# A 512-step recurrence on eight cores: loads spread over the steps, stores joined, filler bursts left out

### What is the reference?

```python
def step(S, inp):
    k_t, v_t, q_t, d_t = inp
    kn = k_t / (jnp.linalg.norm(k_t, axis=-1, keepdims=True) + EPS_NORM)
    qn = q_t / (jnp.linalg.norm(q_t, axis=-1, keepdims=True) + EPS_NORM)
    retrieved = jnp.einsum('bhnv,bhn->bhv', S, kn)
    delta = v_t - retrieved
    S = jnp.tanh(d_t[..., None, None] * S + kn[..., None] * delta[..., None, :])
    Sq = jnp.einsum('bhnv,bhn->bhv', S, qn)
    out = Sq * (Sq * jax.nn.sigmoid(Sq))
    return (S, out)
```

### What does the change do?

Part loads and row loads each wait until one more step of the chunk has been done (steps 3 to 10 for the eight part loads, 11 to 14 for the four row loads). Stores go out once per 16 steps, four of double size, from an `sq_out` of double size. The 16 fillers in front of every 64th step are gone; those of 128 columns stay.

```diff
-    BUSY, BURST, EVERY = 128, 16, 64
+    BUSY = 128
-    PACE = 4
+    FIRST = 3
-        sq_out = sb("rc_sq_out", [P, 2, GROUP // TWO, HH, RV])
+        sq_out = sb("rc_sq_out", [P, 2, TC // TWO, HH, RV])
...
-        def load_parts(eng, c):
+        def load_parts(eng, c, paced=False):
 
             s, t0 = c % 2, c * TC
             for b in range(B):
                 for a in range(PARTS):
+                    if paced:
+                        eng.wait_ge(arg_ps[0], (c - 2) * TC + FIRST + b * (PARTS + 1) + a)
                     eng.dma_start(k_lean[b][a * AROWS:(a + 1) * AROWS, s, :, :].rearrange("r t n -> r (t n)"),
...
+                if paced:
+                    eng.wait_ge(arg_ps[0], (c - 2) * TC + FIRST + b * (PARTS + 1) + PARTS)
                 eng.dma_start(v_lean[b][:, s, :, :].rearrange("r t v -> r (t v)"),
...
-            def store(g):
-                sp.wait_ge(sq_copied, g + 1)
+            def store(c):
+                sp.wait_ge(sq_copied, (c + 1) * PER)
...
-                        sp.dma_start(sq_d[b, odd, :, g * GROUP // TWO:(g + 1) * GROUP // TWO, :, :],
-                                     sq_out[at:at + RH, g % 2, :, :, :]).then_inc(sq_stored[g % 2], 16)
+                        sp.dma_start(sq_d[b, odd, :, c * TC // TWO:(c + 1) * TC // TWO, :, :],
+                                     sq_out[at:at + RH, c % 2, :, :, :]).then_inc(sq_stored[c % 2], 16)
...
             for c in range(CHUNKS):
-                for g in range(TC // GROUP):
-                    if c > 0:
-                        store((c - 1) * (TC // GROUP) + g)
+                if c > 0:
+                    store(c - 1)
                 if c + 2 < CHUNKS:
                     sp.wait_ge(blk_ready, prepared(c))
-                    load_parts(sp, c + 2)
+                    load_parts(sp, c + 2, paced=True)
                 if c + 3 < CHUNKS:
                     sp.wait_ge(lean_ready, prepared(c + 1))
                     for j in range(J):
 
-                        sp.wait_ge(arg_ps[0], c * TC + PACE * j + 1)
+                        sp.wait_ge(arg_ps[0], c * TC + FIRST + B * (PARTS + 1) + j)
                         load_rows(sp, c + 3, (j,))
...
                 if t % TC in begun and t > 0:
                     pe.wait_ge(m_ready, prepared(t // TC) - len(begun) + begun.index(t % TC) + 1)
-                if t % EVERY == 0 and t > 0:
-                    keep_busy(nc, ps[:, SPARE, :], zeros, BURST)
```

More of the change, by code:

```diff
@@ L1587, in recurrence @@
     CHUNKS, GROUPS = T // TC, T // GROUP
-    AROWS = PARTS * RH
+    AROWS, PER = PARTS * RH, TC // GROUP
     SQ0, SPARE = 4, 6
-    BUSY, BURST, EVERY = 128, 16, 64
+    BUSY = 128
     RING = 4
@@ L1624, in recurrence @@
         block = ctx.enter_context(nc.Block())
-        ROW_LD, PARTS_LD = J * 16, B * (PARTS + 1) * 16
+        ROW_LD, PARTS_LD, STORES = J * 16, B * (PARTS + 1) * 16, B * TWO
         def last_step(c):
@@ L1663, in store @@
                         at = RN * (TWO * b + odd)
-                        sp.dma_start(sq_d[b, odd, :, g * GROUP // TWO:(g + 1) * GROUP // TWO, :, :],
-                                     sq_out[at:at + RH, g % 2, :, :, :]).then_inc(sq_stored[g % 2], 16)
+                        sp.dma_start(sq_d[b, odd, :, c * TC // TWO:(c + 1) * TC // TWO, :, :],
+                                     sq_out[at:at + RH, c % 2, :, :, :]).then_inc(sq_stored[c % 2], 16)
             def take_back(tb):
                 for s in range(2):
-                    sp.wait_ge(sq_stored[s], (tb + 1) * (P // GROUP // 2) * PAIRS * 16)
+                    sp.wait_ge(sq_stored[s], (tb + 1) * (P // TC // 2) * STORES * 16)
                 load_results(sp, sq_d, sq_rows, tb, sq_in)
@@ L1693, in _ @@
                     take_back(c // (P // TC) - 1)
-            for g in range(TC // GROUP):
-                store(GROUPS - TC // GROUP + g)
+            store(CHUNKS - 1)
             sp.wait_ge(sq_in, (NT - 1) * LOADS * 16)
             for s in range(2):
-                sp.wait_ge(sq_stored[s], GROUPS // 2 * PAIRS * 16)
+                sp.wait_ge(sq_stored[s], CHUNKS // 2 * STORES * 16)
         @block.vector
@@ L1757, in collect @@
             def collect(g):
+                c, at = g // PER, slice(g % PER * GROUP // TWO, (g % PER + 1) * GROUP // TWO)
                 dve.wait_ge(sq_ps, g + 1)
-                if g >= 2:
-                    dve.wait_ge(sq_stored[g % 2], (g // 2) * PAIRS * 16)
-                nc.vector.tensor_copy(sq_out[:, g % 2, :, :, :], ps[:, SQ0 + g % 2, :].rearrange("p (t h v) -> p t h v", h=HH, v=RV)).then_inc(sq_copied, 1)
+                if c >= 2 and g % PER == 0:
+                    dve.wait_ge(sq_stored[c % 2], (c // 2) * STORES * 16)
+                nc.vector.tensor_copy(sq_out[:, c % 2, at, :, :], ps[:, SQ0 + g % 2, :].rearrange("p (t h v) -> p t h v", h=HH, v=RV)).then_inc(sq_copied, 1)
             for i, steps in enumerate(pieces(0)):
```

### What does the profiler show before the change?

How to read it: one execution, slowest core, us unless ns; L and a number is a source line. 1 busy time by engine, 2 the same in 40 slices (tenths; PEclk the granted TensorE clock), 3 DMA queues, 4 the chain that set the end, 5 groups by cost and what they waited for, 6 DMA issues and landing times. The chain is left out here.

```text
span 1437.2 us, 35658 instructions; the slowest of 8 cores (1396.9 to 1437.2 us)
## 1 busy us (share of the span) xinstructions
PE 1192.1 (83%) x13598; PEld 727.0 (51%) x13598; DVE 861.2 (60%) x1222; ACT 542.8 (38%) x1520; POOL 289.0 (20%) x194
## 2 busy tenths in 40 slices
PE   4476676756835999999999999999999999956774
PEld 1122234632312666665666666666666666634552
DVE  2699973765663965664665656444656656142773
ACT  2665412235660333332333333223333333373133
POOL 5467872642330000000000000000000000002650
PEclk9797787877976999998999999558999999978886
DMA  2000002000097442433332424222323331000000
GB/s 70 1 1 0 1 1 59 1 1 0 12 108 109 95 88 54 88 61 65 78 89 52 88 53 91 57 47 50 79 61 81 77 79 32 8 17 0 1 1 15
DMA packets 95656, 67.23 MB, mean 47 GB/s; under 512 B 74753, under 2 KB 84098, under 8 KB 91266
## 3 DMA queue, kind: packets, MB, share of 16 engines
q1 hardware_dynamic: 94866, 64.07, 21.5%
q10 hardware_dynamic: 624, 0.88, 0.2%
HBM read 54.44 MB, written 10.49 MB: 45 GB/s over the span
## 5 line engine op out<-in xcount | busy, mean ns | idle before, releaser
L1811 PE MATMUL rc_ps<-rc_state,rc_step_m 64*64 64x64 f32 x8192 | 479.1, 237 | 4.5 <-issue 4.4
L1791 ACT ACTIVATE rc_state<-rc_ps 128x128 f32<-128x128 f32 x1024 | 284.4, 278 | 513.2 <-PE rc_ps L1811 513.2
L1811 PEld LDWEIGHTS rc_ps<-rc_state,rc_step_m 64*64 64x64 f32 x8192 | 333.9, 139 | 111.8 <-issue 19.3
L128 PE MATMUL rc_ps<-zeros 128*128 128x128 bf16 (+1 forms) x1230 | 284.2, 259 | 27.6 <-PEq L92 27.6
L1762 DVE COPY rc_sq_out<-rc_ps 128x512 f32<-128x512 f32 x64 | 44.3, 692 | 334.2 <-PE rc_ps L1828 334.2
L1802 PE MATMUL rc_ps<-rc_v_blk,rc_k_blk 72*128 72x128 bf16 x1024 | 239.3, 234 | 0.0
L1892 POOL TENSOR_TENSOR po_y<-po_o,po_rms 128x512 f32<-128x512 f32 x4 | 6.2, 1561 | 870.9 <-DVE po_rms L1984 870.9
L128 PEld LDWEIGHTS rc_ps<-zeros 128*128 128x128 bf16 x1230 | 122.2, 100 | 113.8 <-issue 94.0
L1802 PEld LDWEIGHTS rc_ps<-rc_v_blk,rc_k_blk 72*128 72x128 bf16 x1024 | 98.4, 96 | 73.4 <-issue 0.3
L267 POOL TENSOR_TENSOR ss_prod<-ss_state,ss_c_all 128x512 f32<-128x512 f32 x64 | 115.9, 1836 | 33.1 <-DVE ss_state L391 28.7
L391 DVE TENSOR_TENSOR_SCAN ss_state<-ss_dA,ss_dBu 128x512 f32<-128x512 f32 x64 | 114.3, 1789 | 0.0
(11 more groups left out here) (254 smaller groups left out, 1122.8 us busy)
## 6 DMA issues: line engine op xcount, KB each, us to landing
rc_k_row<-kr_d SPq DMA_DIRECT2D x128, 256.0 KB, 5.5
rc_v_lean<-vp_d SPq DMA_DIRECT2D x60, 144.0 KB
rc_k_lean<-kp_d SPq DMA_DIRECT2D x180, 24.0 KB
sq_d<-rc_sq_out SPq DMA_DIRECT2D x256, 16.0 KB
vp_d<-pr_v_parts SPq DMA_DIRECT2D x8, 384.0 KB, 6.1
by_token<-sq_d SPq DMA_DIRECT2D x32, 64.0 KB, 2.3
kp_d<-pr_k_parts SPq DMA_DIRECT2D x8, 192.0 KB, 7.5
prw_cv<-in_L_attn_b_v_conv_w SPq DMA_DIRECT2D x1, 1024.0 KB, 6.5
```

The source lines that it names most:

```text
L128: nc.tensor.matmul(ps[:, 0:columns], zeros[:, 0:P], zeros[:, 0:columns], start=True, stop=True, skip_group_check=True)
L1791: act.activation(state[:, b, (t + 1) % RING, :, :], ps[:, 2 * b + t % 2, 0:HH * RV].rearrange("p (h v) -> p h v", v=RV), ACT.Tanh).then_in ...
L1811: last = nc.tensor.matmul(ps[at, 2 * b + t % 2, h * RV:(h + 1) * RV], step_m[at, c % 2, t % TC, b * HH + h, :, :].rearrange("p e n -> p (e ...
```

### What were the times without the change?

| | |
|---|---|
| time, median of 2 runs | 1441.14 us (1439.04 to 1443.24) |
| time of the profiled execution | 1438.83 us |
| its span on the slowest core (core 5) | 1437.2 us |
| spans of the eight cores | 1396.9 to 1437.2 us |
| PE busy, share of the span | 1192.1 us, 83% |
| DVE busy | 861.2 us, 60% |
| ACT busy | 542.8 us, 38% |
| tanh of the recurrence, ACT, x1024 | 284.4 us |
| `advance` matmuls, PE, x8192 | 479.1 us |
| all fillers of the kernel, PE, x1230 | 284.2 us |

### Did it help?

The edit saved 4.6% of the run time.

The kernel after takes 1380.06 us (median of 11 runs, 1377.54 to 1583.68); the kernel before, timed beside it, takes 1453.01 us (10 runs, 1434.03 to 1461.38). By the medians it is faster by some 73 us. The ratio is 0.954, with a 95% interval of 0.9502 to 0.9578; it leaves out the runs in a slow state, such as that of 1583.68 us, while the medians are over all runs. Ten of the eleven runs lie between 1377.54 and 1383.16 us; in the one of 1583.68 us a single core (core 2) spans 1582.1 us at a mean clock of 0.74, the other seven 1370.7 to 1378.5 us.

The account below looks back on a forecast made before the run. The prediction took the recurrence as bound by one PE-ACT round per step, about 1.42 us, disturbed by clock falls. Slowest undisturbed core 1402.5 + 1.6 - 22.5 for bursts gave about 1381 us, range 1370 to 1640 us.

Parts of the forecast that it names:

- The time without falls: Whole kernel, no core's clock falling: slowest undisturbed core 1402.5 us, plus 1.6, less 22.5 for bursts, about 1381 us.
- The cost of the bursts: Recurrence: each of seven filler bursts takes 3.40 us, about 3.2 net, so removing them saves 22.5 us, all on the path.
- No recovery without a burst: Recurrence: once PE starves and the clock falls, nothing lifts it again; each step then takes 0.77 us more.
- the case on the other side: Recurrence: PE still starves once on some core; a fall halfway costs 197 us, giving about 1580 us.
- Whether the loads still starve PE: Recurrence: part loads piled before row loads starved PE's instruction stream; at one a step, starving becomes rare. No size given.
- A worry that proved empty: Recurrence's load queue: four row loads over four steps, some 5.7 us, would be no thinner than the 7.61 us before.
- The joined stores: Recurrence: half as many stores, named beside the spread part loads as easing the DMA load; no time given.
- The risk: Whole kernel: slower by over 2%, chance 0.37, against 0.55 for faster by over 2% and 0.08 for within 2%.

### Why was the prediction right, and where its reasons were off?

The prediction gave 1381 us, from 1370 to 1640 us, and the kernel takes 1380.06 us. The range proves little, since it was wide enough to hold the single run of 1583.68 us too; what was tested is the figure of 1381 us and the terms of its sum. The main cause of the gain: before, loads sent in a pile delayed the transfers of PE's instructions (one came 10.5 to 11.2 us after the last ahead of three idle times, where 7.4 us is usual), PE stood idle for up to 1.90 us, and the granted clock of some cores then fell from 1.00 to 0.50 (2.4 to 1.2 GHz) until the next burst of fillers. In each of 20 runs of the kernel before at least one core spanned over 1408 us, 93 spans of 160 in all. With the loads alone spread over the steps, stores and bursts as before, none of 32 spans did, and the kernel took 1404.48 us against 1458.06 us. The remaining 25 us are the bursts themselves, which could go only because the falls had gone.

- **The time without falls.** It was taken as the slowest undisturbed core, 1402.5 us, plus 1.6 us, less the bursts. This held: with loads spread, stores joined and bursts kept the kernel took 1405.08 us, 1.0 us more than the 1404.1 us of the sum. Starting from an undisturbed core made the sum independent of how often the kernel before falls; its own median moved from 1441.14 to 1453.01 us when it was measured again.
- **The cost of the bursts.** Estimated at 3.2 us net each, 22.5 us for seven. Putting them back cost 25.0 us, 3.6 us each: the term was 2.5 us too small. With only the bursts removed from the kernel before, the three cores whose clock did not fall spanned 1373.8 to 1377.7 us, some 24 us less than undisturbed cores with bursts. So a burst's 3.40 us lies on the path whole. The 2.5 us and the 1.0 us above partly cancel, which is luck: the forecast was off by about 1 us, its terms by 1.0 and 2.5 us.
- **No recovery without a burst.** This was the condition of the case on the other side, a time of about 1580 us, and it is shown: with only the bursts removed from the kernel before, it took 1772.26 us, and a core that fell at about 511 us was still at 0.50 at 1550 us. Each step at half clock costs (1769.8 - 1374) / 483 = 0.82 us more, against the 0.77 us of the prediction. A stall put in by hand at step 256 gave 1586.8 us, where the prediction had about 1580 us for a fall halfway.
- **Whether the loads still starve PE.** The prediction took the pile of part loads ahead of the row loads as the cause. The runs bear it out: with the bursts kept, parts in a row with the rows right behind them brought the time back to 1464.17 us, and parts in a row with the rows some steps later gave 1404.18 us. It was incomplete, as row loads sent together disturb as well: in pairs, with the parts spread, they gave 1411.6 us and two long cores in 32. The kernel before did both. In its chunk near 504 us three row loads went out within 2 us: the steps that the first two waited for had passed while the queue was busy with the part loads. How the loss divides between the two stays open.
- **A worry that proved empty.** The prediction counted it against the change that the four row loads would go out no thinner than before, by comparing their total time. That was the wrong measure: 7.61 us before held three row loads within 2 us and the fourth 5.7 us later. The change took 4.76 us for the four but set them 1.2 to 1.6 us apart, and of all eight cores only one had an idle time left that was put down to issue, 0.4 us. Each still takes 4.7 us to land (median), so they go on overlapping.
- **The joined stores.** They were counted among the reliefs. They bring nothing that the time shows: with the loads spread and bursts kept 1405.08 us with them, 1404.48 us without, and alone they left the time at 1456.33 us. Alone, though, they came with fewer long cores, 14 of 40 against 37 of 56 beside them, and whether they make falls rarer stays open.
- **The risk** was priced at 0.37 for slower by over 2%. It came true in one of 11 runs (1583.68 us, one core of eight at a mean clock of 0.74), which the median does not show. No trace of that run is kept, so why its clock fell is not known. The change trades frequent losses of some 40 us for a rare one of some 200 us.

Of the clock, the Trainium skill says ("TensorE: Matmul & The Clock Gate", "What's actually happening") that the throttled state is the default and activity releases it, and that the hardware's observation runs free of the kernel. The second agrees with the runs: with three tanh added at step 256, PE had the same idle time of 0.8 us on all eight cores of the trace, and the clock fell on one of them (in three runs, four of 24 cores ran long). On the first the runs add a limit: with the bursts removed PE went on with the steps for over 1000 us after a fall, busy in 5.00 of 5.00 us, and the clock stayed at 0.50.

### What carries over to other kernels?

On a long chain of small steps, look for idle time inside a group of matmuls that wait for nothing: in this kernel it recurred at the same instruction on most cores when PE's instructions were late. Look then at what was queued on the DMA in the microseconds before, and space large loads by the steps of the compute, mindful that a queue that is late finds its step waits already passed and sends everything at once. Take out fillers that only repair a clock after the cause of its falls is gone, and look at the slowest core of every run, not only at the median, to see whether it is.

### What did the runs show of the hardware that was not expected?

- The DMA share does not tell whether instructions will be late. Of 1384 slices of 4 us in the recurrence (all cores, 480 to 1172 us), the share was 0.80 or more in 124 before, in 171 after, and in 2 with parts in a row and rows later; PE starved again and again only in the first. The landing time of the row loads told more: at the longest 8.5 us before, 7.5 us after.
- The clock can fall after very little: after an idle time of 0.60 us on core 0 of the kernel before and 0.77 us on a core with the added tanh, while 1.36 us on another core (bursts removed, core 2) passed without a fall.
- At half clock PE shows as busy throughout, 5.00 us of 5.00, with 56 to 58 matmuls where full clock has 87 to 92. Only the count and the clock column tell; the busy share does not.
